# Dispatch product of a soft mixture-of-experts layer: 24 products of fp16 parts, or eight fp32 products

**Profile.** How to read it: one execution, slowest core, us unless ns; L and a number is a source line. 1 busy time by engine, 2 the same in 40 slices (tenths; PEclk the granted TensorE clock), 3 DMA queues, 4 the chain that set the end, 5 groups by cost and what they waited for, 6 DMA issues and landing times.

```text
span 1050.8 us, 25149 instructions
## 1 busy us (share of the span) xinstructions
PE 966.2 (92%) x9365; PEld 890.0 (85%) x9365; DVE 827.6 (79%) x2155; ACT 811.1 (77%) x1422; POOL 331.2 (32%) x501
## 2 busy tenths in 40 slices
PE   4989999999999999999867599999999999999997
PEld 3788888888888898898857489999999999999986
DVE  6988888889889889888750578877788788887763
ACT  5868888888888888888843278888888888888885
POOL 4762322322322323223120533333333333333210
PEclk9999999999999999999979599999999999999999
DMA  8007000000000000000169000000000000000000
GB/s 211 2 9 201 1 0 0 0 0 0 0 0 0 0 0 0 0 0 0 30 172 243 1 1 12 11 10 10 10 10 10 10 10 10 10 5 5 10 11 21
DMA packets 53585, 27.16 MB, mean 26 GB/s; under 512 B 2096, under 2 KB 53424, under 8 KB 53552
## 3 DMA queue, kind: packets, MB, share of 16 engines
q1 hardware_dynamic: 53120, 26.57, 9.6%
q10 hardware_dynamic: 432, 0.13, 0.1%
HBM read 22.31 MB, written 4.39 MB: 25 GB/s over the span
## 4 chain that ended last, share of the span: by engine, by line
PE 75%; issue 7%; DVE 6%; ACT 4%; POOL 1%; DMA 1%; DVEq 0%; ACTq 0%; SPq 0%; POOLq 0%
PE bankH L1167 20%; PE bankT L1096 5%; PE bankH L1129 4%; PE bankH L316 4%; PE bankH L317 4%; PE bankH L318 4%; DVE u L896 3%; PE bankM L1027 3%; PE bankM L956 3%; PE bankL L1077 3%; PE bankT L1007 3%; ACT sig L645 2%; PE bankM L1119 2%; PE bankM L962 1%; PE bankL L317 1%
## 5 line engine op out<-in xcount | busy, mean ns | idle before, releaser
L1167 PE MATMUL bankH<-w2s,hT 128*128 128x128 f32 x2048 | 275.4, 278 | 0.0
L1167 PEld LDWEIGHTS bankH<-w2s,hT 128*128 128x128 f32 x2048 | 248.3, 192 | 0.4
L487 POOL TENSOR_TENSOR scale_x<-floor_var,mhalf 128x2 f32<-128x2 f32 x64 | 44.8, 700 | 472.4 <-DVE floor_var L876 472.3
L600 ACT ACTIVATE hT<-bankH 128x512 f32<-128x512 f32 x192 | 114.9, 599 | 44.9 <-PE bankH L318 32.4
L859 DVE TENSOR_TENSOR procl<-bankH,proch 128x512 f16<-128x512 f32 x64 | 44.3, 692 | 103.1 <-ACT proch L616 103.0
L605 ACT ACTIVATE E_c<-bankL,nrowmax 128x512 f32<-128x512 f32 x128 | 86.8, 683 | 8.4 <-DVE nrowmax L790 7.6
L627 ACT ACTIVATE slots_n<-bankH,rslot 128x128 f32<-128x128 f32 x128 | 40.1, 364 | 60.1 <-DVE rslot L904 60.1
L864 DVE TENSOR_TENSOR E_dl<-E_d,E_dh 128x512 f16<-128x512 f32 x128 | 82.2, 684 | 1.7 <-ACT E_d L620 1.7
L600 ACT ACT_TABLE_LOAD x64 | 82.1, 1283 | 1.2
L316 PE MATMUL bankH<-sTh,w1h 128*128 128x512 f32 x192 | 79.3, 413 | 3.1 <-DVE sTl L916 2.8
L605 ACT ACT_TABLE_LOAD x62 | 79.5, 1283 | 1.1
(11 more groups left out here) (288 smaller groups left out, 2886.8 us busy)
## 6 DMA issues: line engine op xcount, KB each, us to landing
toep_early<-resp_dram SPq DMA_DIRECT2D x20, 512.0 KB, 7.3
toep_late<-resp_dram SPq DMA_DIRECT2D x12, 512.0 KB, 7.1
x<-in_L_attn_x SPq DMA_DIRECT2D x8, 512.0 KB, 7.1
out_x<-x SPq DMA_DIRECT2D x15, 256.0 KB, 2.3
raw_w<-in_L_ffn_w SPq DMA_DIRECT2D x2, 256.0 KB, 5.5
raw_se<-in_L_ffn_slot_embeds SPq DMA_DIRECT2D x1, 256.0 KB, 5.7
out_x<-x SPq DMA_DIRECT2D x2, 128.0 KB, 1.9
resp_dram<-respp SPq DMA_DIRECT2D x1, 192.0 KB, 2.7
```

Of the source, the lines that this page charges most:

```text
L600: act.activation(hT[:, k, :], h_bank(k), ACT.Gelu).then_inc(gelu_s[k], 1)
L1167: e = pe.matmul(bankH[:, 1, s * D:(s + 1) * D], hT[:, k, s * P:(s + 1) * P], w2s[:, k, :], start=(k == 0 and s == 0), stop=(k == HT - 1), ...
```

**Timings so far.**

- time, median of 3 runs: 1054.22 us
- span of the profiled execution: 1050.8 us
- PE busy: 966.2 us, 92%
- DVE busy: 827.6 us, 79%
- ACT busy: 811.1 us, 77%
- POOL busy: 331.2 us, 32%
- granted TensorE clock, 200 to 460 us / 600 to 1040 us: 1.00 / 0.99

**Task.**

```python
# x: [32, 256, 128]; 8 experts x 64 slots = 512 slots; hidden 512
def ffn(x, gamma_x, gamma_slot, slot_embeds, w1, w2):
    xn = rms_norm(x, gamma_x)                                # tokens
    se = rms_norm(slot_embeds, gamma_slot)
    logits = einsum('bsd,etd->bset', xn, se)
    dispatch = softmax(logits, axis=1)                       # over the tokens
    slots = einsum('bsd,bset->betd', xn, dispatch)           # the dispatch product
    h = gelu(slots @ w1, approximate=False)
    processed = h @ w2
    combine = softmax(logits.reshape(b, s, e * t), axis=-1)  # over the slots
    return einsum('bnd,bsn->bsd', processed.reshape(b, e * t, d), combine)

x = x + 0.5 * ffn(layernorm(x), ...)
x = x + mixer(layernorm(x), ...)     # projections, long convolution, gate, projection
x = x + 0.5 * ffn(layernorm(x), ...)
```

**Modification.** The dispatch product takes `E_d` and `xn` in fp32. The column of ones moves to `xn`. ScalarE writes the exponentials once, in fp32, at the place where it wrote `E_dh`, and waits for the product of the batch before. VectorE's subtraction and GpSimd's two operations go. The part of the product that stood between the two halves of the combine goes, and all of it now lies ahead of the combine. `E_spare` is an unused tile that takes the room of `E_dh` and `E_dl`.

```diff
-        xn = sb("xn", [P, 2, TT, D], F32)
-        xnh = sb("xnh", [P, 2, TT, D + 1], F16)
-        xnl = sb("xnl", [P, 2, TT, D], F16)
-        zero = sb("zero", [P, TT])
+        xn = sb("xn", [P, 2, TT, D + 1], F32)
...
-        E_dh = sb("E_dh", [P, TT, SLOTS], F16, ffn)
-        E_dl = sb("E_dl", [P, TT, SLOTS], F16, ffn)
+        E_spare = sb("E_spare", [P, 2, TT, SLOTS], F16, ffn)
...
-            def xn_parts(base, i, par, has):
-                if has(2):
-                    pool.wait_ge(xn_s, i + (base + 3))
-                    if has(0):
-                        pool.wait_ge(slots_ps, i + (base + 1))
-                    pool.tensor_tensor(xnh[:, par, :, 0:D], xn[:, par, :, :],
-                                       zero[:, :].unsqueeze(2).to_broadcast([P, TT, D]), ALU.add).then_inc(xnh_s, 1)
-                    pool.wait_ge(xnh_s, i + (base + 3))
-                    pool.tensor_tensor(xnl[:, par, :, :], xn[:, par, :, :], xnh[:, par, :, 0:D], ALU.subtract)\
-                        .then_inc(xnp_s, 1)
...
             def parts(base, i, nxt, has):
                 if has(1):
+                    if has(0):
+                        act.wait_ge(slots_ps, i + (base + 1))
                     for t in range(TT):
                         act.wait_ge(Ld_ps[t], i + (base + 2))
-                        e = act.activation(E_dh[:, t, :], bankL[:, t, :], ACT.Exp)
-                    e.then_inc(Edh_s, 1)
+                        act.activation(E_d[:, t, :], bankL[:, t, :], ACT.Exp).then_inc(Ed_s[t], 1)
...
-                if has(1):
-                    for t in range(TT):
-                        act.activation(E_d[:, t, :], bankL[:, t, :], ACT.Exp).then_inc(Ed_s[t], 1)
...
-                if has(1):
-                    for t in range(TT):
-                        dve.wait_ge(Ed_s[t], i + (base + 2))
-                        e = dve.tensor_tensor(E_dl[:, t, :], E_d[:, t, :], E_dh[:, t, :], ALU.subtract)
-                    e.then_inc(Edl_s, 1)
...
-                def slots_passes(parts, tiles, first_pass, last_pass):
+                def slots_passes(tiles):
 
                     for s in tiles:
-                        dst = slot_ps[:, s // 2, s % 2, :]
-                        for n, (ed, xp, cols) in enumerate(parts):
-                            for t in range(TT):
-                                e = pe.matmul(dst[:, 0:cols], ed[:, t, s * P:(s + 1) * P], xp[:, nxt, t, :],
-                                              start=(first_pass and s % 2 == 0 and n == 0 and t == 0),
-                                              stop=(last_pass and t == TT - 1), skip_group_check=True)
+                        dst = slot_ps[:, s // 2, s % 2, 0:D + 1]
+                        for t in range(TT):
+                            e = pe.matmul(dst, E_d[:, t, s * P:(s + 1) * P], xn[:, nxt, t, :],
+                                          start=(s % 2 == 0 and t == 0), stop=(t == TT - 1), skip_group_check=True)
                     return e
 
                 if has(1):
-                    pe.wait_ge(Edh_s, i + (base + 2))
-                    pe.wait_ge(xnp_s, i + (base + 2))
+                    for t in range(TT):
+                        pe.wait_ge(Ed_s[t], i + (base + 2))
...
-                    hi = ((E_dh, xnh, D + 1), (E_dh, xnl, D))
-                    slots_passes(hi, (0, 1), True, False)
+                    slots_passes((0, 1))
                     if has(0):
                         pe.wait_ge(proc_s, i + (base + 1))
-                    slots_passes(hi, (2, 3), True, False)
+                    slots_passes((2, 3)).then_inc(slots_ps, 1)
...
-                if has(1):
-                    pe.wait_ge(Edl_s, i + (base + 2))
-                    slots_passes(((E_dl, xnh, D + 1),), range(ST), False, True).then_inc(slots_ps, 1)
```

More of the change, by code:

```diff
@@ L258, in macaron_kernel @@
         xn_s, xT_ps, xTh_s, xT_s = (sem(n) for n in ("xn_s", "xT_ps", "xTh_s", "xT_s"))
-        xnh_s, xnp_s = sem("xnh_s"), sem("xnp_s")
         LT_ps, L_ps = sem("LT_ps"), sem("L_ps")
@@ L265, in macaron_kernel @@
         Ed_s = [sem(f"Ed{t}_s") for t in range(TT)]
-        Edh_s, Edl_s = sem("Edh_s"), sem("Edl_s")
         rrow_s, hrrow_s = sem("rrow_s"), sem("hrrow_s")
@@ L410, in _ @@
             pool.memset(mone[:, :], -1.0).then_inc(consts, 1)
-            pool.memset(zero[:, :], 0.0).then_inc(consts, 1)
-            pool.wait_ge(consts, 11)
+            pool.wait_ge(consts, 10)
             count = [0]
@@ L510, in body1 @@
                                        ALU.pow).then_inc(rstd_s, 1)
-                xn_parts(0, i, par, has)
                 if i_is(i, 0):
@@ L562, in body2 @@
                         residual(i, has)
-                xn_parts(NB, i, par, has)
                 ffn_scale(NB, i, par, has)
@@ L685, in _ @@
             for h in range(2):
-                dve.memset(xnh[:, h, :, D:D + 1], 1.0)
+                dve.memset(xn[:, h, :, D:D + 1], 1.0)
             dve.memset(ones[:, :], 1.0).then_inc(ones_s, 1)
@@ L1047, in ffn_body @@
                     for t in range(TT):
-                        e = pe.transpose(bankM[:, 1, t * P:(t + 1) * P], xn[:, par, t, :], ident[:, :])
+                        e = pe.transpose(bankM[:, 1, t * P:(t + 1) * P], xn[:, par, t, 0:D], ident[:, :])
                     e.then_inc(xT_ps, 1)
@@ L1169, in project @@
                 return e
-            pe.wait_ge(consts, 11)
+            pe.wait_ge(consts, 10)
             steps(pe, lambda i, par, has: ffn_body(0, i, par, has), **FFN1)
```

**After the run.** Change in run time: +0.73%.

The kernel after takes 1061.82 us, the median of four runs (1059.63 to 1062.13), against 1053.63 us for the kernel before beside it. The ratio is 1.0073, with a 95% interval from 1.0056 to 1.009. The profiled execution took 1059.63 us, with a span of 1057.8 us.

A forecast was written before the change was run, and what follows sets the result against it. The prediction took TensorE to bound the second FFN pass and a chain through VectorE's u the first. It added 32 x 0.41 = 13 us to 1054 us, giving 1067 us, with a range of 1060 to 1072 us.

The forecast's parts named there:

- Which pass pays: FFN passes: TensorE limits the second, so added work counts there; the first absorbs it in a wait of about 1.03 us.
- What an fp32 product costs: Dispatch product: two instructions of 0.11 us per fp32 product, about 1.79 us for eight, against 1.38 us for the parts.
- How many batches pay: Second FFN pass: 32 batches each pay 0.41 us more of TensorE, 13 us on the path.
- That the rest stays as it is: Outside the second FFN pass: no added time counted; the sum is 1054 us plus only that pass's 13 us.
- The relief of the other engines: Work taken from VectorE, ScalarE and GpSimd: gives nothing in the second pass, perhaps 0 to 0.1 us per batch in the first.

**Why the direction was right and the size too large.**

The forecast was 1067 us, 13 us over the kernel before, and the change measured 1061.8 us, 8 us over it.

**Which pass pays: right, and the main cause.** The forecast said that TensorE sets the pace in the second FFN pass, so that all that the dispatch product gains or loses there counts, and that the first pass waits for a chain through the mixer's u, where the added work would vanish. In two further kernels one pass took the fp32 product and the other kept the parts. With the fp32 product in the first pass alone the first pass took 428.7 us from the fifth to the last batch, as with the parts there; with the fp32 product in the second pass alone the 28 full steps of that pass took 397.1 us instead of 386.4 us. The cause of the slowdown is TensorE's longer product in the second pass: 1.79 us per batch in place of 1.38 us, of which 0.39 us show in each step (13.83 to 14.22 us), 10.6 us over the whole pass. In the first pass the same 0.41 us came out of TensorE's wait for the scaled slots, which fell from 1.03 to 0.62 us per batch. Issuing four of the eight products twice added 0.90 us, and the second pass's step rose by 0.89 us, to 15.11 us, but the first pass's by about 0.1 us only.

**What an fp32 product costs: right.** The forecast read from the second projection that the trace counts two instructions for each fp32 product, each of 0.11 us, and so took 1.79 us for eight products. The trace after counts 1024 instructions for 512 products and has 1.79 us from the first to the combine that follows. In the kernel before 16 fp16 products took 0.91 us, 0.057 us each; one fp32 product at 0.22 us costs four of them. The Trainium skill, "FP8 and Floating Point Precision", section "TensorE Precision Notes", says that true fp32 takes four passes through the array; the 0.22 us against 0.057 us agree. Three fp16 products per pair of tiles were therefore cheaper than one fp32 product, by a quarter.

**How many batches pay: 32 was too many.** The forecast multiplied 0.41 us by 32. Only 28 steps are full ones. In the last three steps of the second pass the mixer's projection no longer stands ahead of the dispatch product, and in the kernel before TensorE has gaps there, 0.16 us of them for `procl`, the low part of the processed slots, in one place of the trace; the two kernels took 41.3 and 41.0 us for the three. The term was 28 x 0.39 = 10.9 us less 0.3 us, and not 13 us.

**That the rest stays as it is: wrong.** The forecast left everything outside of the passes unchanged. The passes alone give 11.0 us (10.6 us in the second and 0.4 us in the first), and the medians lie 8 us apart, so about 3 us were gained elsewhere. In two pairs of profiles, whose spans lie 7.0 and 5.7 us apart and so show rather more of it, the gain stands in two places. From the last transposes of slots in the first pass to the first of the second, the kernel before took 85.1 and 85.6 us and the kernel after 81.4 and 81.9 us, 3.7 us less. The start, up to the fifth batch, was 0.4 and 1.4 us shorter. Both this and the count of batches made the forecast too large.

**The relief of the other engines: right within the passes, overlooked outside of them.** VectorE lost 89 us, GpSimd 84 us and ScalarE 60 us of work, and the forecast took that to be worth nothing, or 0.1 us per batch in the first pass at most. With the fp32 product in both passes and all of the split work kept, the passes had the same lengths as in the two kernels with the fp32 product in one pass (428.8 against 428.7 us in the first, 397.1 us in the second). But that kernel took 1064.07 us, 10.7 us over the kernel before, where the passes alone give 10.4 us on its chip. The two that lost the split work of one pass beat what their passes would give, on the same chip and beyond their intervals: 1058.76 us, 5.4 us over the kernel before in place of 10.4 us, with the fp32 product in the second pass alone; and 1049.39 us, 4.0 us under it in place of 0, with the fp32 product in the first pass alone. Outside of the passes, then, taking the work from the other engines was worth 4 to 5 us on that chip, and about 3 us by the medians of the full change, which ran on others. Part of it lies in the start: from 50 to 70 us TensorE waits up to 2.9 us in one piece with the splits in the first pass and 1.6 us at most without them, and the mean granted clock there was 0.74 to 0.91 in four profiles with them and 1.00 in four without. The step of that stretch took 20.4 to 23.4 us with the splits and 19.9 us in all three profiles of kernels with eight fp32 products and no splits there.

**What shortened the stretch between the passes is open.** About 1.5 us of its 3.7 us is TensorE's clock. In both profiles of the kernel before the products right after the last slots ran at the half level (0.63 us for 512 columns), and that block of twelve products took 4.3 and 4.5 us; in the kernel after they ran at full (0.39 us) and the block took 2.9 us. About 1.3 us lie in the convolution (31.0 and 31.5 us before, 30.1 and 29.8 us after), where TensorE's gaps for which the profile names no releaser add up to 7.2 and 6.3 us before and 4.9 and 5.4 us after. The rest lies in the start of the second pass (26.4 and 25.9 us, then 25.0 and 25.5 us). It isn't the fp32 product at the end of the first pass: the kernel with the parts there and the fp32 product in the second pass alone also took 81.2 us, at the full clock, after the same waits of 1.1 and 1.4 us. With the whole split work kept the stretch took 83.3 us, between the two, with the half level in the same place. That fits a share of the relief, but this is one profile on another chip. The executions of the kernel before alone differ in their mean granted clock, from 0.972 to 0.980, so the place of a fall may be chance too; no run separates the two.

**What to carry to other kernels.**

Count how many instructions the trace shows for one product of the source before pricing a change of its type: here one fp32 product was two instructions and as long as four of fp16, so three fp16 products of parts were the cheaper way on TensorE. Look for the stage in which TensorE has no wait, since there each added tenth of a microsecond is paid once per batch, and multiply by the steps that are full. The work that such a change takes from the other engines was worth nothing in these full steps, and 3 to 5 us in the start and between the passes, where TensorE waits for them. So a change of this kind needn't be taken everywhere: with the fp32 product only in the first pass, where TensorE had the time to spare, the kernel took 1049.39 us, 4.0 us less than before, and with it in both passes 8 us more.

**What the runs showed of the hardware.**

TensorE's clock after the last steps of a pass isn't fixed by the waits just ahead alone. After the same two waits (1.16 and 1.41 us, 1.14 and 1.41 us) the same block of twelve products took 4.46 us in one kernel, mostly at the half level of 1.2 GHz, and 2.89 us (528.26 - 525.37) in another at 2.4 GHz. Two of its products of 512 columns begin 0.43 us apart in the first and 0.24 us apart in the second. The Trainium skill, "Trainium Architecture — The Big Picture", section "The five engines, in one table", states that TensorE's clock is gated, with 1.2 GHz cold and 2.4 GHz in sustained work; the 0.43 and 0.24 us agree with two such levels.

In the start of the program the clock went with the split work: from 50 to 70 us it was granted at 0.74 to 0.91 on average in the four profiles in which TensorE waited 2.9 us in one piece in that stretch, and at 1.00 in the four in which its longest wait there was 1.6 us or less, while its busy time was about the same (15.5 to 15.8 us of the 20 us in the three profiles shown).

An added TensorE load of 0.41 us per batch moved the 27 steps of the first pass by 0.4 us in all in both pairs of profiles of the kernels before and after (429.6 and 430.0 us), and by nothing in another pair (428.7 us twice). The wait behind another chain took up the added work to within 0.02 us per batch.
